# Cross-attention and a mixture of eight experts: six of eight token tiles sent to their two experts through slots in DRAM, with attention cut into three sets of tokens

## What was changed

Two token tiles (set 0) keep the dense experts; the other six (sets 1 and 2, of four and two tiles) are routed. For them VectorE works out each token's rank among the tokens of its two experts, GpSimd writes the token's normalized row twice into a DRAM tensor with 768 places for each expert (12 indirect DMAs of 128 rows of 528 bytes), SyncE loads 19 slot tiles of 128 rows, the number that holds any split of 1,536 rows over eight experts, and TensorE computes each slot tile with the weights of one expert, found by a register. GpSimd scatters each slot tile's output back to rows in a second DRAM tensor (19 indirect DMAs), which SyncE reads back in two loads, and VectorE adds both rows to `x1`. Transposition and value products of attention go by the three sets. Six of the dense experts come ahead of the slot tiles on TensorE, two behind them. The slot rows are zeroed by one DMA early on. The routed tokens' logits take one float32 product in place of three products of parts, and the second layer's weights now share the buffer of the first's.

```diff
+SETS = ((0, 2), (2, 6), (6, 8))
...
+ROW = P + 4
+CUTS = (0, 4, 11, 19)
+SOONER = 6
...
+    DENSE = SETS[0][1]
+    AT = NT - DENSE
+    ROUTED = AT * P
+    ST = (TOP * ROUTED + E * (P - 1)) // P
+    SLOTS = E * ROUTED
...
+    slots_d = nc.dram_tensor("slots_d", (SLOTS + P, ROW), F32).ap()
+    inner_d = nc.dram_tensor("inner_d", (TOP * ROUTED + ST * P, P), F32).ap()
...
+        STEPS = [(0, 2 * n, 2) for n in range(PAIRS)] + [(1, n, 1) for n in range(BT)] + [
+            (2, 2 * n, 2) for n in range(PAIRS)]
+        LAST = (PAIRS, PAIRS + BT, 2 * PAIRS + BT)
...
+                sp.wait_ge(blank_ok, 1)
+                sp.dma_start(slots_d.rearrange("(n p) c -> p n c", p=P),
+                             blank[:, :].unsqueeze(1).to_broadcast([P, SLOTS // P + 1, ROW])).then_inc(blank_in, 16)
...
+            sp.wait_ge(first_ok, 1)
+            sp.wait_ge(rows_sent, TOP * AT * 16)
+            for j in range(ST):
+                begin = sp.value_load(first_i[0:1, j:j + 1], min_val=0, max_val=SLOTS)
+                sp.dma_start(slots[:, j, :], slots_d[bass.ds(begin, P), :]).then_inc(slot_in[j], 16)
...
+            sp.wait_ge(inner_sent, ST * 16)
+            for n in range(2):
+                t0, t1 = n * AT // 2, (n + 1) * AT // 2
+                sp.dma_start(inner_n[:, t0:t1, :, :].rearrange("p t k c -> p (t k) c"),
+                             back[:, TOP * t0:TOP * t1, :]).then_inc(back_in[n], 16)
+            sp.wait_ge(y_ok, DENSE * E)
+            sp.dma_start(rows[:, 0:DENSE, :], x1[:, 0:DENSE, :]).then_inc(out_sent, 16)
+            for n in range(2):
+                t0, t1 = DENSE + n * AT // 2, DENSE + (n + 1) * AT // 2
+                sp.wait_ge(sum_ok, n + 1)
...
+            root_offset(2)
+            pool.wait_ge(blank_in, 16)
+            for s in (1, 2):
+                pool.wait_ge(norm2_x, SETS[s][1])
+                pool.wait_ge(row_ok, 4 * s)
+                for t in range(SETS[s][0] - DENSE, SETS[s][1] - DENSE):
+                    for k in range(TOP):
+                        g.indirect_dma_start(slots_d, bass.IndirectOffsetOnAxis(ap=place_i[:, k, t:t + 1], axis=0),
+                                             row[:, t, :], None).then_inc(rows_sent, 16)
+            for j in range(ST):
+                pool.wait_ge(target_ok, 1 if j < CUTS[1] else 2 if j < CUTS[2] else 3)
+                pool.wait_ge(inner_ok, j + 1)
+                g.indirect_dma_start(inner_d, bass.IndirectOffsetOnAxis(ap=target_i[:, j:j + 1], axis=0),
+                                     inner[:, j, :], None).then_inc(inner_sent, 16)
...
+            for e in range(SOONER):
+                silu_dense(e)
+                if e == 0:
+                    normed(1)
+                if e == 1:
+                    norm_apply(2)
+                    normed(2)
+                if e == 2:
                     leaning(1)
+                if e == 4:
+                    leaning(2)
...
+            def slots_high(j):
+                act.wait_ge(slot_ps, j + 1)
+                if j > 2:
+                    act.wait_ge(sg_ps, j - 2)
+                s_.activation(tile(q_p[0], DENSE + j % 3), bank[SLOT_BANK[j % 2]][:, 0:P], ACT.Copy).then_inc(slot_hi, 1)
+
+            def silu_slots(j):
+                act.wait_ge(sg_ps, j + 1)
+                if j > 1:
+                    act.wait_ge(sprod_ok, j - 1)
+                s_.activation(silu_s[:, j % 2, :], bank[j % 2][:, 0:2 * P], ACT.Silu).then_inc(ssilu_ok, 1)
+
+            def turned_prod(j):
+                act.wait_ge(sturn_ps, j + 1)
+                if j > 1:
+                    act.wait_ge(inner_ps, j - 1)
+                s_.activation(prod_t[:, j % 2, :], bank[PROD_BANK[j % 2]][:, 0:2 * P], ACT.Copy).then_inc(sturn_ok, 1)
+
+            slots_high(0)
+            slots_high(1)
+            for j in range(ST):
+                silu_slots(j)
+                if j + 2 < ST:
+                    slots_high(j + 2)
+                if j > 0:
+                    turned_prod(j - 1)
+            turned_prod(ST - 1)
+            for e in range(SOONER, E):
+                silu_dense(e)
...
+            def places(s):
+
+                place, at, one, t = small(s, 64, E), spare(s, 2), spare(s, 4), slice(SETS[s][0] - DENSE,
+                                                                                     SETS[s][1] - DENSE)
+                ranks = bank[RANK_BANK][:, 0:size(s) * E].rearrange("p (t n) -> p t n", n=E)
+                dve.wait_ge(rank_ps, s)
+                chain.step(v.tensor_tensor(at, ranks, area[:, :].unsqueeze(1).to_broadcast([P, size(s), E]), ALU.add))
+                for k in range(TOP):
+                    chain.step(v.scalar_tensor_tensor(one, place, float(k), at, ALU.is_equal, ALU.mult))
+                    chain.step(v.tensor_reduce(place_f[:, k, t], one, X, ALU.add))
+                v.tensor_copy(place_i[:, :, t], place_f[:, :, t]).then_inc(row_ok, 1)
+                v.tensor_copy(row[:, t, P + 1], place_f[:, 0, t]).then_inc(row_ok, 1)
+                dve.wait_ge(lean_ok, s + 1)
+                v.tensor_scalar(row[:, t, P + 2], lean[:, those(s)], 0.5, 0.5, ALU.mult, ALU.add).then_inc(row_ok, 1)
+                v.tensor_scalar(row[:, t, P + 3], lean[:, those(s)], -0.5, 0.5, ALU.mult, ALU.add).then_inc(row_ok, 1)
...
+            def slot_tiles():
+
+                counts = bank[RANK_BANK][:, 64:64 + E]
+                wide = [P, ST, E]
+                chain.step(v.tensor_tensor(steps[:, :, :], counts.unsqueeze(2).to_broadcast([P, E, AT]), steps[:, :, :],
+                                           ALU.is_gt))
+                chain.step(v.tensor_reduce(tiles[:, :], steps[:, :, :], X, ALU.add))
...
+                v.tensor_scalar(first_i[:, :], first[:, :], float(SLOTS), None, ALU.min).then_inc(first_ok, 1)
...
+            residuals(2)
+            squares(2)
+            route_combine(0)
+            for e in range(SOONER):
+                gated(e)
+                if e > 0:
+                    weighed(e - 1)
+                if e == 1:
                     route_groups(1)
-                if u == 9:
                     route_experts(1)
-                if u == 10:
-                    route_combine(1)
-                if u % 2 and u > 2:
-                    weighed(u // 2 - 1)
-            weighed(UNITS - 1)
+                if e == 3:
+                    places(1)
+                    route_groups(2)
+                    route_experts(2)
+                if e == 4:
+                    places(2)
+                    slot_tiles()
+            weighed(SOONER - 1)
...
+            slots_low(0)
+            slots_low(1)
+            for j in range(ST):
+                gated_slots(j)
+                if j + 2 < ST:
+                    slots_low(j + 2)
+                if j == 0:
+                    slot_targets(0)
+                if j > 1:
+                    if j - 2 in CUTS[1:3]:
+                        dve.wait_ge(share_ok, CUTS.index(j - 2) + 1)
+                    shared(j - 2)
+                if j == CUTS[1]:
+                    slot_targets(1)
+                if j == CUTS[2]:
+                    slot_targets(2)
+            shared(ST - 2)
+            shared(ST - 1)
+            for e in range(SOONER, E):
+                gated(e)
+            for e in range(SOONER, E):
+                weighed(e)
+
+            for n in range(2):
+                t0, t1 = n * AT // 2, (n + 1) * AT // 2
+                to = x1[:, DENSE + t0:DENSE + t1, :]
+                dve.wait_ge(back_in[n], 16)
+                chain.step(v.tensor_tensor(to, to, inner_n[:, t0:t1, 0, :], ALU.add))
+                v.tensor_tensor(to, to, inner_n[:, t0:t1, 1, :], ALU.add).then_inc(sum_ok, 1)
...
+            for e in range(SOONER):
+                gate_up(e)
+                if e == 0:
                     normed(1)
-                if u == 6:
+                if e == 2:
+                    normed(2)
+                if e == 3:
+                    ranks(1)
+                    gates(2)
+                if e > 0:
+                    down_product(e - 1)
+                if e == 1:
                     gates(1)
-                if u % 2 and u > 2:
-                    down_product(u // 2 - 1)
-            down_product(UNITS - 1)
+                if e == 4:
+                    ranks(2)
+            down_product(SOONER - 1)
...
+            def turn_slots(j):
+                pe.wait_ge(slot_in[j], 16)
+                if j > 1:
+                    pe.wait_ge(slot_lo, j - 1)
+                nc.tensor.transpose(bank[SLOT_BANK[j % 2]][:, 0:P], slots[:, j, 0:P], ident[:, :]).then_inc(slot_ps, 1)
+
+            def gate_up_slots(j):
+                pe.wait_ge(slot_lo, j + 1)
+                pe.wait_ge(sprod_ok, j - 1) if j > 1 else pe.wait_ge(prod_ok, SOONER)
+                product(bank[j % 2][:, :], [tile(q, DENSE + j % 3) for q in q_p],
+                        [w[:, bass.ds(begin(j), 4 * P)] for w in w_flat]).then_inc(sg_ps, 1)
+
```

(206 more changed lines are left out.)

552 lines of the change are left out of this document (304 added, 248 removed).

## The computation

```python
def reference(x, ctx, mask, Wq, bq, Wk, bk, Wv, bv, Wo, bo, gate_w, w13, w2):
    x = x + xattn(layernorm(x), ctx, mask, Wq, bq, Wk, bk, Wv, bv, Wo, bo)   # softmax(QK'/sqrt(128)) V Wo + bo
    return x + ffn(layernorm(x), gate_w, w13, w2)

def ffn(x, gate_w, w13, w2):           # 8 experts, hidden 128, inner 256
    scores = softmax(x @ gate_w.T)
    ids, w = grouped_topk(scores)      # best 2 of 4 groups of two, of those the best 2 experts; w sums to 1
    combine = zeros(T, 8).at[arange(T)[:, None], ids].add(w)
    gate, up = split(einsum('th,eih->tei', x, w13))
    act = silu(gate) * up * combine[:, :, None]
    return einsum('tei,ehi->th', act, w2)
```

## The kernel as it stood

| what | value |
|---|---|
| time, median of 3 runs | 148.45 us (147.91 to 149.65) |
| the profiled execution's own time | 147.49 us |
| its span in the profile | 145.4 us |
| mean granted clock of TensorE | 0.988 |
| PE busy | 129.9 us (89%), 717 matmuls |
| DVE busy | 83.7 us (58%) |
| ACT busy | 55.4 us (38%) |
| POOL busy | 25.0 us (17%) |
| chain that ended last | PE 77%, ACT 7%, DVE 6%, DMA 4% |

### One profiled run, no edit

The page is one execution under the profiler, slowest core; times in us unless marked ns, Lnnn a source line. Parts: engine busy times, 40 slices in busy tenths (PEclk is TensorE's granted clock), DMA queues, the critical chain, the costliest instruction groups (busy, mean ns, idle before and its releaser), DMA issues.

```text
span 145.4 us, 2131 instructions
## 1 busy us (share of the span) xinstructions
PE 129.9 (89%) x717; PEld 102.7 (71%) x717; DVE 83.7 (58%) x272; ACT 55.4 (38%) x98; POOL 25.0 (17%) x43
## 2 busy tenths in 40 slices
PE   0794998499999999991999999999999999999992
PEld 0442766476664766680788998889998899988991
DVE  0667888683340480179828438985556555464553
ACT  0456029866637447407334113322133311333110
POOL 6203006999940002000300000000000000000000
PEclk9999999999999999999599999999999999999999
DMA  3949600000000000070000000000002000000002
GB/s 104 295 114 419 291 0 0 5 0 0 0 2 0 0 5 0 0 288 0 0 0 2 5 0 0 0 0 5 0 0 72 0 0 7 0 0 0 0 0 72
DMA packets 3721, 6.13 MB, mean 42 GB/s; under 512 B 512, under 2 KB 2944, under 8 KB 3456
## 3 DMA queue, kind: packets, MB, share of 16 engines
q1 hardware_dynamic: 3136, 5.67, 11.4%
q10 hardware_dynamic: 576, 0.34, 0.8%
HBM read 5.49 MB, written 0.52 MB: 41 GB/s over the span
## 4 chain that ended last, share of the span: by engine, by line
PE 77%; ACT 7%; DVE 6%; DMA 4%; issue 3%; SPq 1%; DVEq 0%; ACTq 0%
PE bank L638 13%; PE bank L639 12%; PE bank L640 12%; PE bank L691 11%; PE bank L784 9%; PE bank L783 9%; PE bank L685 6%; ACT prob L320 4%; DMA keys_t<-in_ctx_t 4%; PE bank L730 1%; PE bank L662 1%; DVE x L610 1%; ACT L393 1%; ACT q_p_hi L325 1%; PE bank L649 1%
## 5 line engine op out<-in xcount | busy, mean ns | idle before, releaser
L398 ACT ACTIVATE prob<-bank 128x512 f32<-128x512 f32 x32 | 19.0, 596 | 48.8 <-PE bank L640 48.8
L598 DVE TENSOR_TENSOR prob<-prob,bank 128x512 f32<-128x512 f32 x32 | 22.0, 687 | 14.1 <-PE bank L640 9.1
L638 PE MATMUL bank<-q_p_hi,w_p_hi 128*128 128x512 f32 x64 | 27.2, 425 | 3.1 <-DVE prob L598 3.1
L610 DVE SCALAR_TENSOR_TENSOR x<-bank,comb,x 128x128 f32<-128x128 f32 x64 | 17.9, 344 | 14.6 <-PE bank L784 14.6
L639 PE MATMUL bank<-q_p_lo,w_p_hi 128*128 128x512 f32 x64 | 25.7, 401 | 0.0
L640 PE MATMUL bank<-q_p_hi,w_p_lo 128*128 128x512 f32 x64 | 25.5, 398 | 0.0
L784 PE MATMUL bank<-w,prob 128*128 128x128 f32 x128 | 24.7, 275 | 0.0
L783 PE MATMUL bank<-w,prob 128*128 128x128 f32 x128 | 24.7, 274 | 0.0
L783 PEld LDWEIGHTS bank<-w,prob 128*128 128x128 f32 x128 | 20.4, 191 | 1.1
L691 PE MATMUL bank<-p_t,keys_n 128*128 128x512 f32 x40 | 19.9, 592 | 0.0
L784 PEld LDWEIGHTS bank<-w,prob 128*128 128x128 f32 x128 | 19.4, 192 | 0.0
(11 more groups left out here) (107 smaller groups left out, 127.0 us busy)
## 6 DMA issues: line engine op xcount, KB each, us to landing
w_f<-in_w_t SPq DMA_DIRECT2D x1, 2048.0 KB, 9.0
w<-in_w_t SPq DMA_DIRECT2D x1, 1024.0 KB, 4.7
keys_n<-in_ctx_n SPq DMA_DIRECT2D x1, 640.0 KB, 4.5
x_n<-in_x SPq DMA_DIRECT2D x2, 256.0 KB, 3.9
keys_t<-in_ctx_t SPq DMA_DIRECT2D x2, 256.0 KB, 5.2
w_all<-in_weights ACTq DMA_DIRECT2D x1, 256.0 KB, 3.6
out<-x SPq DMA_DIRECT2D x1, 256.0 KB, 2.3
out<-x SPq DMA_DIRECT2D x2, 128.0 KB, 1.9
```

The lines of the kernel that those rows point to most:

```text
L398: s.activation(silu[:, u % 2, :], bank[2 * (u % 2)][:, :], ACT.Silu).then_inc(silu_ok, 1)
L598: v.tensor_tensor(prod[:, n % PRODS, :], silu[:, n % 2, :], bank[2 * (n % 2) + 1][:, :], ALU.mult).then_inc(prod_ok, 1)
L610: v.scalar_tensor_tensor(x1[:, t, :], y_place(m, i), comb[:, t, e:e + 1], x1[:, t, :], ALU.mult, ALU.add).then_inc(y_ok, 1)
L638: mm(out, lhs[0], rhs[0], start=start, stop=False, **grouped)
```

## Measured

Change in run time: +2.4%.

The changed kernel takes 153.63 us (median of 4 runs, 151.81 to 156.21) against 148.54 us for the kernel before. Two of those four, the profiled one among them, fell in a slower state that executions of the kernel before show as well, so every ratio here compares fast executions alone, which for the changed kernel took 151.81 to 152.81 us. The ratio is 1.0243, 95% interval 1.0156 to 1.033: the kernel is slower by some 3.6 us, where 143.5 us was forecast.

The account below looks back on a forecast made before the run. TensorE was taken to bound the kernel, its experts' part falling from 72 to about 50 us; with added waiting, slot tiles run from 99 to 131 us, the end adds 9 to 10, span about 141, time 143.5 us, range 134 to 155.

Parts of the forecast that it names:

- the experts begin at 63 us: Start of the experts' stage, with routing's two sets, ranks, slot addresses and six experts' products and sums making about 25 us.
- an idle wait of some ten microseconds: TensorE ahead of the first slot tile, idle some ten microseconds until that tile begins near 99 us.
- Its price of a scatter: Indirect DMAs on GpSimd, estimated at 1.2 us each, two thirds of a store's 1.9 us, since landings overlap.
- Routing: Two sets, ranks, slot addresses and six experts' products and sums take about 25 us, so addresses stand near 88 us.
- Eight of the twelve scatters: Scatters on GpSimd ahead of the slot tiles: eight of the twelve were to run ahead.
- The term of the slot tiles: 19 slot tiles at 1.65 us each with the waits between engines, 31 us, ending near 131 us.
- The end: Last scatter, read back, two sums and store: three transfers in a row, 9 to 10 us, hiding two dense experts.
- The rival that was named: Each indirect DMA holds GpSimd 2 us, delaying and outlasting the slot tiles: time near 156 us; chance of slower 0.36.

## Looking back

### Why the prediction was wrong

The prediction had the experts begin at 63 us, an idle wait of some ten microseconds in front of the slot tiles, slot tiles from 99 to 131 us, and an end at 141 us of the profile, so a gain of 5 us. The kernel became 2.4% slower, by some 3.6 us. The main cause is a start of the experts 5.0 us later than before; from there to the end the change only breaks even, since the waits that it brings in (18.6 us) are as large as the products that it saves (19.0 us).

- **The step that failed: "the experts begin at 63 us".** That is the kernel before's start. The change also puts attention in another order (fewer tiles of scores ahead of the first transposed probabilities, the key bias ahead of the query copy, the second half's transposes behind a sum of two bias rows on VectorE), and the first product of the experts comes at 68.0 us in place of 63.0 in a run that keeps that order. With attention's first part put back to the order of before, and the slot targets (the rows to which the slot tiles' outputs go) worked out in five groups in place of three, the kernel took 148.06 us, level with the kernel before; with the five groups alone it took 152.2 us. So the order of attention is worth 4.1 us there, as much as the whole loss. This is shown only together with the five groups: put back alone, the order brought the start to 64.1 us but the time only to 150.66 us, 1.1 us less by the ratios and within the noise, since the pause at a group of slot targets, which waits for loads still to be issued, cost 2.4 us more in its trace. Which of the reorderings costs how much wasn't tried one by one, and neither was what keeps the last 1.1 us of the start.
- **Why the sending gains nothing: waits as large as the products saved.** From the experts' first product to the end, TensorE is busy 76.5 of 82.4 us before and 57.5 of 82.0 us with the sending. The largest piece of the idle time is the wait for the scatters: with the slot tiles loaded from a zeroed region that waits for no scatter (the routed experts' contribution left out) the kernel took 143.98 us, by the ratios 7.8 us less than with the wait, and 2.8% faster than before; up to 1 us of it may come from its faster issuing of the loads.
- **That wait was in the prediction, at the right size partly by luck.** It put 36 us between the start of the experts and the first slot tile, and the trace has 34.7 (68.0 to 102.7). Its price of a scatter was right, 1.2 us for the 1.26 at which GpSimd issued them. But two other parts were wrong and nearly cancel. Routing was to take 25 us to the last addresses, and in the changed kernel's trace it took 19.8 (71.9 to 91.7). Eight of the twelve scatters were to run ahead of those addresses, and only four had been issued by then, so that GpSimd's queue, and not VectorE, set the last scatter.
- **The term of the slot tiles was too small by 4.4 us.** It was 19 times 1.65 us, and the tiles were put from 99 to 131 us. In the run with five groups 36.4 us pass from the first slot transpose (102.69 us) to the issue of the last scatter (139.14 us). The steady tile is below the forecast: 19 times 1.47 us are 27.9 us. The other 8.5 us are 1.3 us ahead of the first slot product, 1.1 us more for the first three tiles (the granted clock was 0.50 there, 1.2 GHz, behind an idle wait of 8.3 us), 2.2 us at four groups of targets, and 3.9 us behind the last tile.
- **The end was nearly right.** It was put at 9 to 10 us behind the last slot tile, and took 10.9 us (139.14 to 150.0): a landing of 2.2 us, a read back of 4.5 us, two sums and the store. The forecast counted the read back as one of three transfers and gave it no price of its own. The Trainium skill, "DMA: Bandwidth & Descriptors", section "Anatomy of one DMA — SWDGE (gpsimd) path", gives a DMA a fixed part of about 2.0 us however small it is, most of it the receipt of the last write; the scatters of 64 and 66 KB here landed in 2.2 to 2.5 us, which agrees.
- **The sum of the misses.** In the profile of the run with five groups, whose time is that of the changed kernel, the start is 5.0 us later than forecast, the stretch up to the first slot tile 1.3 us shorter, the slot tiles 4.4 us longer and the end 0.9 us longer: 9.0 us, from the 141 us of the forecast to 150.0.
- **What was not the cause.** The place of the two dense experts: with all eight ahead of the slot tiles the kernel took 152.15 us, the same within the measurement. TensorE's clock in the wait, as far as one run shows it: filled with products of zeros, the mean granted clock rose from 0.90 to 0.97 and the time, 153.01 us, can't be told from the changed kernel's. In that trace the first tiles ran faster, and the wait for the loads behind them took back what they gained; with five groups a fill wasn't tried, so about 1 us for the clock stays open.
- **The rival that was named**, 2 us of GpSimd for each indirect DMA, didn't come true; the slower side came by another way, a part of the diff that the sum had taken as unchanged.

### What to carry to other kernels

When a change moves the entry of a stage, price the stages ahead of it from the diff too: a start time read from the old trace holds only as long as the order that made it. Work that is saved on the busiest engine must be set against the waits that the saving brings in, end to end from one fixed milestone; here 19.0 us of products bought 18.6 us of idle time. Where rows are sent by indirect DMAs, count the issues on their one engine and the span from the first to the last, since it is the last one that the receiver waits for. And where two waits follow each other, mending either alone may show next to nothing: here the earlier start came through in full only together with the finer groups of targets behind it.

### What the runs showed of the hardware

Indirect DMAs of 128 rows of 528 bytes held GpSimd for 0.96 us each (the first 1.2) with 0.30 us between two of them, also in the run in which slot loads were in flight beside them: twelve took 15 us. Loads whose address SyncE reads into a register first were issued one in 1.1 us (19 in 20.9 us), not much faster than TensorE took a slot tile (1.47 us), so that whoever asked for loads far ahead waited mostly for the issuing, and less for the landing (1.9 us at the median). A run at a clearly higher mean granted clock (0.97 for 0.90) wasn't measurably faster: its first seven slot tiles took 9.1 us for 10.1, and the wait for loads behind them lost 2.4 us more.
